# Stacking the last 64 contracted rows of a three-pass down projection into full 128-row passes

### What is the reference?

```python
def fp4_linear(x, w):
    xq = fp4_quant_dequant(x)
    wq = fp4_quant_dequant(w)
    return jnp.einsum('bsk,nk->bsn', xq, wq)
...
gate = fp4_linear(x, w_gate)        # 256 -> 704
y = fp4_linear(x, w_up)             # 256 -> 704
h = jax.nn.silu(gate) * y
return fp4_linear(h, w_down)        # 704 -> 256
```

### Which lines change?

The weights of the last chunk are kept in one tile of 128 partitions, the high part in rows 0 to 63 and the low part in rows 64 to 127. The last 64 columns of the quantised hidden values are written twice, next to each other, where 64 zero columns stood, so that the transpose gives them in both halves of the partitions; a small GpSimd multiply, which comes ahead of the large one and is waited for, writes the second copy. The last chunk is then two passes over 128 rows (high values by stacked weights, low values by stacked weights) in place of three over 64 rows; this also adds the product of the two low parts. In the carry block the quantised down weights get the same second copy, by one more VectorE multiply per half, and one more ScalarE copy per half takes the stacked part out.

```diff
--- before.py
+++ after.py
@@ -101,13 +101,14 @@
 
         guT_hi = sb("guT_hi", [P, HALVES, 2, INNER], F32R)
         guT_lo = sb("guT_lo", [P, HALVES, 2, INNER], F32R)
-        wdT_hi = sb("wdT_hi", [P, KCH, DIM], F32R)
-        wdT_lo = sb("wdT_lo", [P, KCH, DIM], F32R)
+        wdT_hi = sb("wdT_hi", [P, KCH - 1, DIM], F32R)
+        wdT_lo = sb("wdT_lo", [P, KCH - 1, DIM], F32R)
+        wd_tail = sb("wd_tail", [P, DIM], F32R)
         d_cur = sb("d_cur", [P, HALVES, COLS])
         carry_block(nc, allocator, sem, bank, s_loc, ident, powT, rows, d_cur, guT_hi, guT_lo, wdT_hi, wdT_lo,
-                    w_down)
+                    wd_tail, w_down)
         tile_block(nc, allocator, sem, bank, s_loc, ident, AT, CmT, powT, Dbc, rows, d_cur, guT_hi, guT_lo,
-                   wdT_hi, wdT_lo, x_rows, out_rows)
+                   wdT_hi, wdT_lo, wd_tail, x_rows, out_rows)
 
 
 def quantise_scales(dve, inv, back, amax, ready):
@@ -532,16 +533,17 @@
 
 
 def carry_block(nc, allocator, sem, bank, s_loc, ident, powT, rows, d_cur, guT_hi, guT_lo, wdT_hi, wdT_lo,
-                w_down):
+                wd_tail, w_down):
     with ExitStack() as stack:
         sb = allocator(stack)
         dn_raw = sb("dn_raw", [P, HALVES, INNER])
         grid = sb("grid", [P, INNER])
         mag = sb("mag", [P, INNER])
-        dn_quant = sb("dn_quant", [P, HALVES, INNER])
+        dn_quant = sb("dn_quant", [P, HALVES, KCH * P])
         amax = sb("amax", [P, INNER // QBLOCK])
         inv = sb("inv", [P, INNER // QBLOCK])
         back = sb("back", [P, INNER // QBLOCK])
+        tail_hi = sb("tail_hi", [P, DIM], F32R)
 
         CARRY = 7
 
@@ -611,12 +613,13 @@
                                               ident[:ROWS_W, :ROWS_W])
                 else:
                     t = i - PIECES
-                    pe.wait_ge(dn_quantised, t + 1)
+                    pe.wait_ge(dn_quantised, 2 * t + 2)
                     pe.wait_ge(w_lo, b + 2)
-                    for c in range(KCH):
-                        n = P if c < KCH - 1 else KLAST
-                        t_ = pe.transpose(bank[:n, b + c // 4, (c % 4) * P:(c % 4 + 1) * P],
-                                          dn_quant[:, t, c * P:c * P + n], ident[:, :])
+                    for c in range(KCH - 1):
+                        pe.transpose(bank[:, b + c // 4, (c % 4) * P:(c % 4 + 1) * P],
+                                     dn_quant[:, t, c * P:(c + 1) * P], ident[:, :])
+                    t_ = pe.transpose(bank[:, b + 1, (KCH - 5) * P:(KCH - 4) * P],
+                                      dn_quant[:, t, (KCH - 1) * P:KCH * P], ident[:, :])
                 t_.then_inc(w_turned, 1)
 
         def halves(i):
@@ -631,9 +634,10 @@
             b = place(i)
             cols = slice((i - PIECES) * P, (i - PIECES + 1) * P)
             whole = bank[:, b:b + 2, :].rearrange("p b n -> p (b n)")[:, 0:(KCH - 1) * P]
+            tail = bank[:, b + 1, (KCH - 5) * P:(KCH - 4) * P]
             return ((wdT_hi[:, 0:KCH - 1, cols], wdT_lo[:, 0:KCH - 1, cols], whole.rearrange("p (c n) -> p c n", n=P)),
-                    (wdT_hi[:KLAST, KCH - 1, cols], wdT_lo[:KLAST, KCH - 1, cols],
-                     bank[:KLAST, b + 1, (KCH - 5) * P:(KCH - 4) * P]))
+                    (wd_tail[:KLAST, cols], None, tail[:KLAST]),
+                    (tail_hi[KLAST:, cols], wd_tail[KLAST:, cols], tail[KLAST:]))
 
         @block.scalar
         def _(act):
@@ -654,7 +658,7 @@
                     if i == (FIRST_STAGE + STAGES * t) * PIECES // CHUNKS:
                         act.wait_ge(dn_scaled, t + 1)
 
-                        need(act, dn_quantised, t)
+                        need(act, dn_quantised, 2 * t)
                         act.activation(mag[:, :], grid[:, :], ACT.Abs, scale=ROUND).then_inc(dn_mag, 1)
 
         @block.vector
@@ -687,8 +691,11 @@
                     round_off(dve, grid[:, :], mag[:, :], dn_grid)
                 else:
                     dve.wait_ge(dn_grid, t + 1)
-                    dve.tensor_tensor(blocks16(dn_quant[:, t, :]), blocks16(mag[:, :]), spread(back[:, :], P, INNER),
-                                      ALU.mult).then_inc(dn_quantised, 1)
+                    dve.tensor_tensor(blocks16(dn_quant[:, t, 0:INNER]), blocks16(mag[:, :]),
+                                      spread(back[:, :], P, INNER), ALU.mult).then_inc(dn_quantised, 1)
+                    dve.tensor_tensor(blocks16(dn_quant[:, t, INNER:KCH * P]), blocks16(mag[:, INNER - KLAST:INNER]),
+                                      spread(back[:, (INNER - KLAST) // QBLOCK:], P, KLAST), ALU.mult)\
+                        .then_inc(dn_quantised, 1)
 
 
             dve.memset(entering(0), 0.0)
@@ -706,11 +713,12 @@
             for t in range(HALVES):
                 dve.wait_ge(dn_hi, t + 1)
                 for hi, low, src in dn_parts(PIECES + t):
-                    dve.tensor_tensor(low, src, hi.bitcast(F32), ALU.subtract).then_inc(dn_lo, 1)
+                    if low is not None:
+                        dve.tensor_tensor(low, src, hi.bitcast(F32), ALU.subtract).then_inc(dn_lo, 1)
 
 
 def tile_block(nc, allocator, sem, bank, s_loc, ident, AT, CmT, powT, Dbc, rows, d_cur, guT_hi, guT_lo,
-               wdT_hi, wdT_lo, x_rows, out_rows):
+               wdT_hi, wdT_lo, wd_tail, x_rows, out_rows):
     with ExitStack() as stack:
         sb = allocator(stack)
         NB_X, NB_H = DIM // QBLOCK, INNER // QBLOCK
@@ -792,7 +800,7 @@
         h_rounded = sem("h_rounded")
         h_grid_ready = sem("h_grid_ready")
         h_q_ready = sem("h_q_ready")
-        h_pad = sem("h_pad")
+        h_tail_ready = sem("h_tail_ready")
         hT_hi_ready = sem("hT_hi_ready")
         hT_rest = sem("hT_rest")
         hT_lo_ready = sem("hT_lo_ready")
@@ -864,7 +872,6 @@
         def _(pool):
             for const, value in ((eps, EPS), (minus_half, -0.5), (minus_one, -1.0)):
                 pool.memset(const[:, :], value).then_inc(const_ready, 1)
-            pool.memset(h_q[:, INNER:KCH * P], 0.0).then_inc(h_pad, 1)
             pool.wait_ge(const_ready, 3)
 
             def iteration(j, k):
@@ -893,6 +900,11 @@
                     pool.wait_ge(h_grid_ready, prev.n + 1)
                     if quant.live:
                         pool.wait_ge(x_inv_ready, quant.n + 1)
+
+                    pool.tensor_tensor(blocks16(h_q[:, INNER:KCH * P]), blocks16(h_mag[:, INNER - KLAST:INNER]),
+                                       spread(h_back[:, prev.parity, (INNER - KLAST) // QBLOCK:], P, KLAST), ALU.mult)\
+                        .then_inc(h_tail_ready, 1)
+                    pool.wait_ge(h_tail_ready, prev.n + 1)
                     pool.tensor_tensor(blocks16(h_mag), blocks16(h_mag),
                                        spread(h_back[:, prev.parity, :], P, INNER), ALU.mult).then_inc(h_q_ready, 1)
                 elif quant.live:
@@ -922,7 +934,6 @@
 
         @block.tensor
         def _(pe):
-            pe.wait_ge(h_pad, 1)
             pe.wait_ge(minus_ready, 1)
 
             def turn(out, block, first, last):
@@ -945,11 +956,11 @@
 
                 if old.live:
                     pe.wait_ge(h_q_ready, old.n + 1)
+                    pe.wait_ge(h_tail_ready, old.n + 1)
 
                     need(pe, hT_lo_ready, 2 * old.n)
-                    for c in range(4, KCH):
-                        t_ = turn(bank[:, HT_B, (c - 4) * P:(c - 3) * P], h_q[:, c * P:(c + 1) * P], c == 4,
-                                  c == KCH - 1 and not nxt.live)
+                    turn(bank[:, HT_B, 0:P], h_q[:, 4 * P:5 * P], True, False)
+                    t_ = turn(bank[:, HT_B, P:2 * P], h_q[:, 5 * P:6 * P], False, not nxt.live)
                 if nxt.live:
                     pe.wait_ge(x_q_ready, nxt.n + 1)
 
@@ -1013,11 +1024,13 @@
                     if carried.live:
 
                         pe.wait_ge(d_kept, carried.n + 1)
-                    todo = [(P if c < KCH - 1 else KLAST, c, a, w) for c in range(KCH)
-                            for a, w in ((hT_hi, wdT_hi), (hT_hi, wdT_lo), (hT_lo, wdT_hi))]
-                    for i, (n, c, a, w) in enumerate(todo):
-                        mm = pe.matmul(bank[:, FFN, 0:DIM], a[:n, c, :], w[:n, c, :],
-                                       start=i == 0, stop=i == len(todo) - 1)
+                    for c in range(KCH - 1):
+                        for i, (a, w) in enumerate(((hT_hi, wdT_hi), (hT_hi, wdT_lo), (hT_lo, wdT_hi))):
+                            pe.matmul(bank[:, FFN, 0:DIM], a[:, c, :], w[:, c, :],
+                                      start=c == 0 and i == 0, stop=False)
+                    for a in (hT_hi, hT_lo):
+                        mm = pe.matmul(bank[:, FFN, 0:DIM], a[:, KCH - 1, :], wd_tail[:, :],
+                                       start=False, stop=a is hT_lo)
                     mm.then_inc(ffn_ready, 1)
 
             run(pe, iteration)
```

### What did one profiled run look like?

The page is one execution under the profiler, slowest core; times in us unless marked ns, Lnnn a source line. Parts: engine busy times, 40 slices in busy tenths (PEclk is TensorE's granted clock), DMA queues, the critical chain, the costliest instruction groups (busy, mean ns, idle before and its releaser), DMA issues.

```text
span 1686.5 us, 33749 instructions
## 1 busy us (share of the span) xinstructions
PE 1645.9 (98%) x10228; PEld 1511.3 (90%) x10228; DVE 1266.5 (75%) x3091; ACT 850.2 (50%) x1732; POOL 778.9 (46%) x1190
## 2 busy tenths in 40 slices
PE   7999999999879999999999999999999999999997
PEld 6888888887769999999999999999999999999997
DVE  2465655453458888888888888888888888888886
ACT  3444444443135555555555555555555555555554
POOL 0000000000066666666666666666666666666663
PEclk9999999999579999999999999999999999999999
DMA  5111111110000000000101010100010100000000
GB/s 131 38 40 47 39 48 39 48 37 0 24 19 23 28 29 28 28 31 25 31 25 31 25 31 25 31 25 31 25 31 25 31 28 28 29 27 30 26 25 23
DMA packets 57532, 54.24 MB, mean 32 GB/s; under 512 B 5286, under 2 KB 57254, under 8 KB 57510
## 3 DMA queue, kind: packets, MB, share of 16 engines
q1 hardware_dynamic: 56822, 53.82, 10.6%
q10 hardware_dynamic: 688, 0.13, 0.1%
HBM read 37.16 MB, written 16.78 MB: 32 GB/s over the span
## 4 chain that ended last, share of the span: by engine, by line
PE 69%; DVE 2%; POOL 1%; ACT 1%; issue 0%; POOLq 0%; DVEq 0%; ACTq 0%
PE bank L939 28%; PE bank L1019 17%; PE bank L930 7%; PE bank L981 7%; PE bank L1000 7%; PE bank L992 3%; DVE h L1147 0%; DVE h L121 0%; DVE h_amax L1154 0%; DVE h_q L126 0%; DVE h L1101 0%; ACT h_q L1059 0%; ACT h L1077 0%; POOL rstd L917 0%; POOL h_q L896 0%
## 5 line engine op out<-in xcount | busy, mean ns | idle before, releaser
L939 PE MATMUL bank<-guT_hi,xT_hi 128*128 128x352 f32 x1024 | 365.6, 357 | 0.0
L939 PE MATMUL bank<-guT_hi,xT_lo 128*128 128x352 f32 x1024 | 330.6, 323 | 0.0
L939 PE MATMUL bank<-guT_lo,xT_hi 128*128 128x352 f32 x1024 | 330.6, 323 | 0.0
L896 POOL TENSOR_TENSOR h_q<-h_q,h_back 128x704 f32<-128x704 f32 x128 | 178.2, 1392 | 265.4 <-DVE h_q L126 265.4
L1019 PE MATMUL bank<-wdT_hi,hT_hi 128*128 128x256 f32 (+1 forms) x768 | 230.7, 300 | 2.2 <-ACT hT_lo L1068 2.2
L1147 DVE TENSOR_TENSOR h<-bank,h 128x704 f32<-128x704 f32 x128 | 114.1, 892 | 140.0 <-PE bank L939 136.3
L1019 PE MATMUL bank<-wdT_lo,hT_hi 128*128 128x256 f32 (+1 forms) x768 | 217.0, 283 | 0.0
L1019 PE MATMUL bank<-wdT_hi,hT_lo 128*128 128x256 f32 (+1 forms) x768 | 216.5, 282 | 0.0
L866 POOL MEMSET eps<- 128x2 f32 x1 | 0.1, 100 | 459.7 <-POOLq L536 459.7
L1039 ACT ACTIVATE hT_hi<-bank 128x256 fp32r<-128x256 f32 x128 | 49.1, 383 | 305.4 <-PE bank L930 300.6
L939 PEld LDWEIGHTS bank<-guT_lo,xT_hi 128*128 128x128 f32 x1024 | 194.6, 190 | 3.3
(11 more groups left out here) (143 smaller groups left out, 4134.7 us busy)
## 6 DMA issues: line engine op xcount, KB each, us to landing
x_tok<-in_L_attn_x_dram SPq DMA_DIRECT2D x32, 512.0 KB, 3.7
rows<-in_L_attn_x_dram SPq DMA_DIRECT2D x128, 128.0 KB, 2.1
out_dram<-rows SPq DMA_DIRECT2D x128, 128.0 KB, 1.7
rows<-in_L_ffn_w_gate_dram SPq DMA_DIRECT2D x1, 704.0 KB
rows<-in_L_ffn_w_up_dram SPq DMA_DIRECT2D x1, 704.0 KB
dn_raw<-in_L_ffn_w_down_dram SPq DMA_DIRECT2D x1, 704.0 KB, 4.1
s_loc<-in_L_attn_W_u_dram SPq DMA_DIRECT2D x1, 256.0 KB, 3.4
s_loc<-in_L_attn_W_g_dram SPq DMA_DIRECT2D x1, 256.0 KB, 3.9
```

Source lines behind the costliest of these rows:

```text
L896: pool.tensor_tensor(blocks16(h_mag), blocks16(h_mag), spread(h_back[:, prev.parity, :], P, INNER), ALU.mult).then_inc(h_q_ready, 1)
L939: mm = pe.matmul(bank[:, b + n, 0:HALF_N], a[:, kh, :], w[:, kh, g, n * HALF_N:(n + 1) * HALF_N], start=i == 0, stop=i == len(todo) - 1)
```

### How fast was the old version?

| quantity | value |
|---|---|
| timed, median of 3 | 1687.55 us (1686.78 to 1688.03) |
| span of the profiled execution | 1686.5 us |
| busy: TensorE matmul, weight load | 1645.9 us (98%), 1511.3 us (90%) |
| busy: VectorE, ScalarE, GpSimd | 1266.5 us (75%), 850.2 us (50%), 778.9 us (46%) |
| stretch 600 to 1600 us: TensorE busy, VectorE busy, granted clock | 1000.00 us, 864.77 us, 1.00 |
| carry block, about 402 to 462 us | TensorE 48.79 us busy of 60, VectorE 25.80 us |
| GpSimd rescaling of the hidden values (L896), 704 elements per partition | 1392 ns each |
| GpSimd wait before L914 for VectorE's statistics, 700 to 1600 us | 106.9 us in 97 waits |

### What did the forecast say?

The prediction took TensorE to bound the tile block, with VectorE next. From 1687.55 us it took 51 us (0.40 us per tile, 128 tiles) and added 1 us for the carry block: 1637.5 us, expected 1638, range 1632 to 1652.

### What happened to the run time?

New time over old: 0.9667, so faster.

With the change the kernel takes 1630.94 us in the median (1630.22 to 1633.50), against 1687.79 us measured beside it before. The ratio of the two is 0.9667, with a 95% interval of 0.9654 to 0.9680: 3.3% faster. The forecast was 1638 us, with a range of 1632 to 1652, so the direction was right, and the gain was larger than forecast and 1 us beyond the range: 57 us in place of 50.

The account below looks back on a forecast made before the run.

Parts of the forecast that it names:

- From the last full pass to the first transpose the tile saves 0.40 us, 0.12 for the pass and 0.28 at the switches: TensorE, end of the down projection: 0.76 us from last full pass to first transpose becomes 3 x 0.12 = 0.36 us.
- the way to 1662 us: Transposes still start late behind full passes, second row group costs as before: only 0.2 us per tile goes; no separate chance.
- the switch back: TensorE, from the last 64-row pass to the transposes: they start 0.21 us after it, losing about 0.1 us.
- Times 128 tiles: Tile block: the 0.40 us saved per tile counts for 128 tiles, 51 us in all.
- The added GpSimd multiply hides: Tile block: the 64-column multiply, estimated at 0.3 us with its wait, fits in GpSimd's 1.1 us wait per tile for statistics.
- the way to 1690 us: GpSimd's multiply delays scaled input, ScalarE and VectorE past 1.1 us idle; VectorE sets at least 9.3 us; no separate chance.
- About 1 us in the carry block: Carry block: a few small added VectorE and ScalarE instructions cost about 1 us once.
- VectorE's idle time shrinks and does not reach zero: Tile block: VectorE's idle time until the up product is done falls from 1.1 to about 0.7 us per tile.

### Why the prediction had the mechanism right and the gain too small

**Main cause of the result.** TensorE bounds the steady part, and each tile of it became 0.46 us shorter (9.31 to 8.85 us). Of that, 0.12 us is the pass that is no longer issued; the other 0.34 us is the price of going from passes over 128 rows to passes over 64 rows and back, once per tile. With the last three passes padded with zero rows to 128, and no pass removed, the kernel took 1645.9 us beside 1689.8 us, 44 us less; with one of the three 64-row passes left out and both changes of height kept, it took 1676.9 us beside 1687.4 us, 11 us less (8 to 15). Together that is 54 of the 57 us measured. In the traces, over the same 120 tiles, the padding took off 41.6 us and the missing pass 14.4 us, together 56.0 us, and the change 55.7 us. With the three short passes set apart among the full ones, which makes six changes of height per tile of the same 18 passes, it took 1785.5 us (timed once), 98 us more.

**"From the last full pass to the first transpose the tile saves 0.40 us, 0.12 for the pass and 0.28 at the switches": right as far as it went.** The stretch went from 0.76 to 0.36 us, as forecast from the starts of the passes. Transposes behind full passes do not start late: 0.12 us after the last one (1004.83 to 1004.95), so the way to 1662 us that was named beside the forecast did not come about.

**The step that failed: the switch back was priced up to the start of the first transpose only.** In these traces a change of height costs twice, about 0.1 us before the first pass of the new height and again, 0.06 to 0.10 us, between that one and the next. On the way down to 64 rows the prediction counted both halves (0.21 and 0.22 us where 0.12 was due). On the way back it counted one: the second half falls behind the first transpose, inside the eight transposes, and those were taken as unchanged. They went from 0.85 to 0.79 us. These 0.06 us are 7 us over 120 tiles, the largest term of the miss; the others are below. The trace of before held the sign: the first group of transposes is recorded with 0.44 us where the next group of the same form has 0.38, and its successor starts 0.27 us after it (1004.55 to 1004.82) where the next one comes after 0.22 (1004.82 to 1005.04). After the change the two distances are 0.22 and 0.21 us. With the short passes moved to the front, the transposes took 0.79 us in the kernel of before too, and the second half appeared between the first and the second full pass (0.22 us where 0.12 is due).

The right sum is this. The same two down projections in the chain, before and then after, 120 tiles apart:

```profile
508.67 2.34 PE bank L1019 x18
...
1626.28 2.33 PE bank L1019 x18
```

```profile
507.38 1.79 PE bank L1029 x15
...
1569.26 1.79 PE bank L1029 x15
```

So 1117.6 us became 1061.9 us between the two, 55.7 us or 0.464 us per tile. The span shrank by 58.1 us in all (the timed medians by 57); the other 2.4 us lie at the ends: 1.3 us ahead of the first and 1.1 us behind the last. Ahead of it the clock accounts for about as much. The small group of passes before the block's first gate product began at 482.92 us before and at 482.88 after, but the first up product began at 490.48 and at 488.80, 1.7 us earlier. Between them lies the first gate product: 3.67 us (485.07 to 488.74) in a stretch (480 to 490 us) with a granted clock of 0.54, so mostly at the 1.2 GHz level, and 2.00 us after (483.99 to 485.99), in a stretch at 0.95, so mostly at 2.4 GHz. The added multiply, which stands on the chain there, took 0.37 us of it back. Why the clock was lower in the one run was not tried and stays open, and so does what the 1.1 us at the end consist of, beyond 0.44 us for one more down projection with its transposes.

**"Times 128 tiles": too many.** TensorE sets the pace of 120 tiles; the last ones follow VectorE and ScalarE, mostly 7.2 us for each (VectorE's multiply with the up product starts at 1651.45 and 1658.68 us before, at 1594.19 and 1601.42 after). Counting eight too many put about 3 us into the forecast gain that are not there, and so hid nearly half of the missing term. That the forecast came as near as 1 us to its range is in part this cancelling, which was luck. The sum of the misses: 7.7 us too little over 120 tiles (0.46 in place of 0.40 us each), 3.2 us too much for eight tiles, 1 us booked as a cost, and 2.4 us gained at the ends make 7.9 us. The spans shrank by 58.1 us and the forecast gain was 50, so that is what they differ by; the timed medians differ by 7 us.

**"The added GpSimd multiply hides": right in the steady part.** It takes 0.29 us (293 ns). Without it the kernel took 1633.5 us, 0.9661 of the kernel before against 0.9667 with it, and the period stayed 8.85 us. GpSimd's wait for the statistics took it up: 23.4 us in 800 us of the steady part with the multiply, 57.7 us without. Outside the steady part it stands on the chain twice, when the pipeline fills and when it empties (0.30 us at 498.27 and at 1585.40 us), which no timed run resolves. So the way to 1690 us, a GpSimd multiply that holds VectorE up, did not come about either.

**"About 1 us in the carry block": not shown either way.** VectorE's busy time between 402 and 462 us was 25.87 us and 25.80 before, but the tile block's first copy started at 462.81 us after the change and at 461.24 before. The three kernels that only leave out or move 64-row passes, with the old carry block, have it between 462.05 and 463.07 us, so the traces differ by more than the term.

**"VectorE's idle time shrinks and does not reach zero": right.** Its wait for the up product fell from 1.12 to 0.79 us per tile (0.7 was forecast), so by this wait VectorE is the next bound, about 0.8 us away in a period of 8.85 us.

The Trainium skill, page "TensorEngine Tiling (Array Packing)", section "Key Properties", says that "Changing tiling mode (not just tile) drains the TensorE", and in its section "Available Configurations" it lists tiles of 64x128 apart from those of 128x128. The traces, which mark the short passes 64*128 and the others 128*128, agree with it: the load that is otherwise 0.12 us ahead of its pass waits until the change, and a change down and up again costs 0.34 us in front of transposes and 0.39 us between full passes. No run here tells a drain from another reason for the late load. The page "TensorE: Matmul & The Clock Gate" of the Trainium skill, section "LDWEIGHTS (loading the stationary operand)", says that the time of a load goes by its columns and not by its rows; here loads of 64 and of 128 rows take 0.18 and 0.19 us, which agrees.

### What carries over to other kernels?

On TensorE, price a pass by the distance between starts, and look at two steps at every change of contraction height (the number of contracted rows), not at one: the first late start and the one after it. A short remainder costs as much per pass as a full chunk (0.12 us at 256 columns here) and the change to it and back costs about three passes more (0.34 us here), so pad it with zeros if nothing better is there, and fill the empty rows with a second product if the operands can be stacked. Where the short passes must stay, keep them together and in one place.

### What was new about the hardware?

- A change between 128 and 64 contracted rows costs 0.34 to 0.39 us there and back, whether one, two or three short passes stand between (two and three gave the same steps, one gave 0.39 us between full passes).
- It falls in two halves of about 0.1 us each way: before the first pass of the new height, and between it and the second. Where transposes follow, the second half is 0.06 us and lies inside them.
- Zero rows cost nothing here: three padded passes follow each other every 0.12 us like all others, and padding alone brought 44 us of 57.
